# A fourth probability buffer, a deeper pair queue and later group tails in the attention stage of an adaLN transformer layer

## The diff under test

In the modulation, the row is accumulated in two PSUM tensors by turns, and the first matmul of a half waits for the row copy of the half before the last instead of for the last copy of the half before. In attention there are 4 probability buffers in place of 3, the queue holds 3 fronts in place of 2, the tail of a group is emitted after the front that follows its last back (or at the end of the head), and the tail of the second group broadcasts into bank 1 of `pacc` in place of bank 0.

```diff
--- before.py
+++ after.py
@@ -236,7 +236,7 @@
     s_out = es.enter_context(nc.semaphore("s_out"))
 
     mod_evac = {}
-    mod_state = {"t_prev": None, "s_prev": None}
+    mod_state = {"t_prev": None, "s_prev": None, "row_prev": None}
     misc = {}
 
     def emit_mod_half(mb, half, ring, pma, pmt):
@@ -244,8 +244,8 @@
             u = (mb * 2 + half) * 4 + dq
             sl0, buf0, ld0 = ring.push(d_wmodA[u, :, :])
             w0 = [ld0, misc["v_siluc"]]
-            if dq == 0 and mod_state["s_prev"] is not None:
-                w0.append(mod_state["s_prev"])
+            if dq == 0 and mod_state["row_prev"] is not None:
+                w0.append(mod_state["row_prev"])
             for dcl in range(4):
                 em.op("tensor",
                       lambda t, b=buf0, dcl=dcl, dq=dq: t.matmul(
@@ -259,6 +259,8 @@
         if mod_state["t_prev"] is not None:
             wv.append(mod_state["t_prev"])
         sev = em.op("scalar", lambda s: s.copy(rowm[0:1, 0:512], pma), waits=wv, inc=True)
+        mod_state["row_prev"] = mod_state.get("row_cur")
+        mod_state["row_cur"] = sev
         sev2 = sev
         for j in range(4):
             mc = mb * 8 + half * 4 + j
@@ -433,6 +435,7 @@
     p_rs = es1.enter_context(nc.psum_tensor("p_rs", [1, 128], F32))
     p_rq = es1.enter_context(nc.psum_tensor("p_rq", [1, 128], F32))
     p_ma = es1.enter_context(nc.psum_tensor("p_ma", [1, 512], F32))
+    p_ma2 = es1.enter_context(nc.psum_tensor("p_ma2", [1, 512], F32))
     p_mt = es1.enter_context(nc.psum_tensor("p_mt", [128, 1], F32))
     p_bc1 = es1.enter_context(nc.psum_tensor("p_bc1", [128, 512], F32))
     ringB = Ring(em, es1, "rB", 4, 2048, BF16)
@@ -459,7 +462,9 @@
 
     if SUB1 >= 1:
         for mbh in range(10):
-            emit_mod_half(mbh // 2, mbh % 2, ringB, p_ma[0:1, 0:512], p_mt[:, :])
+            emit_mod_half(mbh // 2, mbh % 2,
+                          ringB, (p_ma if mbh % 2 == 0 else p_ma2)[0:1, 0:512],
+                          p_mt[:, :])
         v_ca1 = em.op("vector", lambda v: v.tensor_scalar_add(ca1[:, :], mod_sb[:, 16:32],
                                                               1.0),
                       waits=[mod_evac[31]], inc=True)
@@ -485,7 +490,7 @@
         x_free[slot] = v_h
         if s_idx < 14 and SUB1 >= 1:
             emit_mod_half((10 + s_idx) // 2, (10 + s_idx) % 2, ringB,
-                          p_ma[0:1, 0:512], p_mt[:, :])
+                          (p_ma if s_idx % 2 == 0 else p_ma2)[0:1, 0:512], p_mt[:, :])
     if SUB1 >= 1 and PHASES >= 2:
         emit_clamp(32, gacl)
 
@@ -507,7 +512,7 @@
     vfm = es2.enter_context(nc.sbuf_tensor("vfm", [128, 2048], BF16))
     vtok = es2.enter_context(nc.sbuf_tensor("vtok", [128, 2048], BF16))
     q_sb = es2.enter_context(nc.sbuf_tensor("q_sb", [128, 1024], BF16))
-    pt_sb = [es2.enter_context(nc.sbuf_tensor(f"pt{i}", [128, 1024], BF16)) for i in range(3)]
+    pt_sb = [es2.enter_context(nc.sbuf_tensor(f"pt{i}", [128, 1024], BF16)) for i in range(4)]
     negm_b = es2.enter_context(nc.sbuf_tensor("negm_b", [128, 512], BF16))
     rl_b = es2.enter_context(nc.sbuf_tensor("rl_b", [128, 512], BF16))
     m4 = es2.enter_context(nc.sbuf_tensor("m4", [128, 8], F32))
@@ -521,7 +526,7 @@
     g = {"pacc": [None, None], "pst": [None, None], "ptv": [None, None],
          "plr": None, "pz": None, "negm": None, "rl": None, "rowa2": None,
          "k": None, "v": None, "vt": None, "q": None, "pp": [None, None],
-         "ptsb": [None, None, None], "zread": None}
+         "ptsb": [None, None, None, None], "zread": None}
 
     def proj_quarters(dst_sb, w_units, n_q, moving_fn, evac_scale, prev_use, qtr_base=0):
         last = None
@@ -614,7 +619,7 @@
     def emit_pair_front(h, grp, R, p, negm_row, negm_done, vtok_done):
         tca, tcb = 2 * p, 2 * p + 1
         pr = pair_rot[0] % 2
-        pti = pt_rot[0] % 3
+        pti = pt_rot[0] % 4
         pair_rot[0] += 1
         pt_rot[0] += 1
         ptens = pstp if pr == 0 else pacc
@@ -785,15 +790,16 @@
                           waits=w_rc + [g["ngrow" + str(grp)]], inc=True)
             em.drain("vector")
             g["plr"] = v_rec
-            w_rl = [v_rec, g["pacc"][0]]
+            bk = grp
+            w_rl = [v_rec, g["pacc"][bk]]
             if g["rl"] is not None:
                 w_rl.append(g["rl"])
             if g["pp"][1] is not None:
                 w_rl.append(g["pp"][1])
-            g_rl = emit_bcast(nrow[:, :], rl_b[:, :], pacc[:, 0:512], waits=w_rl,
-                              bf=True)
+            g_rl = emit_bcast(nrow[:, :], rl_b[:, :],
+                              pacc[:, bk * 512:bk * 512 + 512], waits=w_rl, bf=True)
             g["pp"][1] = g_rl
-            g["pacc"][0] = g_rl
+            g["pacc"][bk] = g_rl
             g["rowa2"] = g_rl
             g["ngrow" + str(grp)] = g_rl
             v_z = em.op("vector",
@@ -806,11 +812,18 @@
             g["rl"] = v_z
             g["zlast"] = v_z
 
+        tail_due = []
+
         def pop_back():
             (grp0, R0, nrow0, ctx) = pend_q.pop(0)
             t_av = emit_pair_back(ctx, R0, vt_last)
             if not any(e[0] == grp0 for e in pend_q):
                 g["ngrow" + str(grp0)] = em.mark("tensor")
+                tail_due.append((grp0, t_av, nrow0))
+
+        def flush_tails():
+            while tail_due:
+                (grp0, t_av, nrow0) = tail_due.pop(0)
                 grp_tail(grp0, t_av, nrow0)
 
         for grp in range(2):
@@ -839,10 +852,12 @@
             for p in range(R // 2):
                 ctx = emit_pair_front(h, grp, R, p, nrow[:, :], s_ng, vt_last)
                 pend_q.append((grp, R, nrow, ctx))
-                while len(pend_q) > 2:
+                flush_tails()
+                while len(pend_q) > 3:
                     pop_back()
         while pend_q:
             pop_back()
+        flush_tails()
         g["k"] = em.mark("tensor")
         g["v"] = em.mark("tensor")
         g["vt"] = em.mark("tensor")
```

## The computation

```python
mod = (_silu(L0_c) @ L0_wmod).reshape(L0_c.shape[0], 6, 1, -1)
sa, ca, ga, sb, cb, gb = (mod[:, 0], mod[:, 1], mod[:, 2], mod[:, 3], mod[:, 4], mod[:, 5])
ga = (2 * (ga >= 0) - 1) * jnp.maximum(jnp.abs(ga), 0.25)
gb = (2 * (gb >= 0) - 1) * jnp.maximum(jnp.abs(gb), 0.25)
h = _layernorm(x) * (1 + ca) + sa
x = x + ga * attn(h)      # 16 heads of 128, causal softmax over 2048 tokens, output projection
h = _layernorm(x) * (1 + cb) + sb
x = x + gb * ffn(h)       # 8 experts, top 2, and a gated shared expert
# attn, per head:
scores = jnp.einsum('bhse,bhme->bhsm', q, k) * scale
pattern = jax.nn.softmax(jnp.where(causal, -1e9, scores), axis=-1)
z = jnp.einsum('bhsm,bhme->bhse', pattern, v)
```

## The kernel as it stood

| | us |
|---|---|
| time, 2 runs | 4298.85 and 4585.23 (median 4442.04) |
| profiled execution, its own time | 4297.97 |
| its span (slowest core) | 4296.4 |
| TensorE matmul busy | 3449.6 (80%) |
| VectorE busy | 1183.3 (28%) |
| ScalarE busy | 673.5 (16%) |
| mean granted TensorE clock, over the 8 cores | 0.834 to 0.839 |

### Its profile

One profiled execution on the slowest core, in us unless ns is written; L12 is line 12 of the kernel. 1 busy time (PEld: TensorE's weight loads), 2 busy tenths in 40 slices (PEclk: granted clock), 3 DMA queues, 4 the chain that ended last, 5 costly groups with the idle time before them and its releaser, 6 DMA issues. The chain is left out here.

```text
span 4296.4 us, 46988 instructions; the slowest of 8 cores (4282.5 to 4296.4 us)
## 1 busy us (share of the span) xinstructions
PE 3449.6 (80%) x14133; PEld 1369.5 (32%) x14394; DVE 1183.3 (28%) x2423; ACT 673.5 (16%) x1120; POOL 469.1 (11%) x891
## 2 busy tenths in 40 slices
PE   3544487777777787777779439999999999999997
PEld 0122222222222222222224214444444444444443
DVE  0144422222222223222222531221222312212222
ACT  0133222222222222222220310000000000000000
POOL 1100000000000000000001002121221211212211
PEclk8566678777778778777779669999999999999998
DMA  9888400001101111111113006455554554544544
GB/s 204 141 147 147 84 15 15 15 15 15 15 15 15 15 15 15 15 15 15 15 15 59 15 6 95 66 78 71 74 77 73 74 81 72 79 69 74 79 70 117
DMA packets 128933, 246.57 MB, mean 57 GB/s; under 512 B 15681, under 2 KB 56770, under 8 KB 126402
## 3 DMA queue, kind: packets, MB, share of 16 engines
q0 software_dynamic: 125824, 209.92, 33.1%
q1 hardware_dynamic: 2882, 33.63, 2.4%
HBM read 444.94 MB, written 8.39 MB: 106 GB/s over the span
## 5 line engine op out<-in xcount | busy, mean ns | idle before, releaser
L538 PE MATMUL pacc<-h_full,rA 128*128 128x512 bf16 x2512 | 593.2, 394 | 40.0 <-DMA rA<-wk 20.1
L1211 PE MATMUL pdn<-ysb,rD 128*128 128x512 bf16 x2510 | 565.6, 386 | 16.2 <-DVE ysb L1155 10.9
L1101 PE MATMUL px<-h,rA 128*128 128x512 bf16 x2508 | 564.6, 380 | 3.9 <-ACT comb L327 1.2
L1126 PE MATMUL px<-h,rA 128*128 128x512 bf16 x2508 | 562.2, 379 | 2.7
L538 PEld LDWEIGHTS pacc<-h_full,rA 128*128 128x128 bf16 x2560 | 256.1, 101 | 364.3 <-issue 91.9
L1143 DVE TENSOR_TENSOR ysb<-x1s,px 128x1024 bf16<-128x1024 bf16 x80 | 97.7, 1221 | 960.4 <-PE px L1126 960.4
L1211 PEld LDWEIGHTS pdn<-ysb,rD 128*128 128x128 bf16 x2560 | 253.3, 99 | 327.1 <-issue 35.8
L1101 PEld LDWEIGHTS px<-h,rA 128*128 128x128 bf16 x2560 | 251.1, 98 | 304.9 <-issue 4.6
L1126 PEld LDWEIGHTS px<-h,rA 128*128 128x128 bf16 x2560 | 250.4, 98 | 302.1
L1221 DVE SCALAR_TENSOR_TENSOR x_own<-pdn,gbcl,x_own 128x512 f32<-128x512 f32 x320 | 240.3, 751 | 341.7 <-PE pdn L1211 341.7
L1115 ACT ACTIVATE x1s<-px 128x1024 bf16<-128x1024 f32 x80 | 81.9, 1024 | 1479.8 <-PE px L1101 1479.8
(11 more groups left out here) (149 smaller groups left out, 2421.0 us busy)
## 6 DMA issues: line engine op xcount, KB each, us to landing
rB<-wmodA POOLq DMA_DIRECT2D x96, 512.0 KB, 10.0
rA<-wg POOLq DMA_DIRECT2D x128, 256.0 KB, 4.9
rA<-wu POOLq DMA_DIRECT2D x128, 256.0 KB, 5.0
rD<-wd POOLq DMA_DIRECT2D x256, 128.0 KB, 5.6
xl<-ximg SPq DMA_DIRECT2D x16, 1024.0 KB, 12.2
rA<-wk POOLq DMA_DIRECT2D x32, 256.0 KB, 5.4
rA<-wq POOLq DMA_DIRECT2D x32, 256.0 KB, 4.8
rA<-wv POOLq DMA_DIRECT2D x32, 256.0 KB, 4.7
```

The costliest lines, as they stand in the source:

```text
L538: t.matmul(pacc[:, bank * 512:bank * 512 + 512], ub[:, (dc % 8) * 128:(dc % 8) * 128 + 128], moving_fn(dc, qtr), start=(dc == 0), stop=(dc ...
L1101: lambda t, ub=ub, dc=dc, half=half: t.matmul(px1[:, half * 512:half * 512 + 512], ub[:, (dc % 8) * 128:(dc % 8) * 128 + 128], h2[:, dc * ...
L1126: lambda t, ub=ub, dc=dc, half=half: t.matmul(px3[:, half * 512:half * 512 + 512], ub[:, (dc % 8) * 128:(dc % 8) * 128 + 128], h2[:, dc * ...
L1211: t.matmul(pdn[rot][:, :], ub[:, dloc * 128:dloc * 128 + 128], ysb[:, hc * 1024 + th * 512: hc * 1024 + th * 512 + 512], start=(hc == 0), ...
```

## Expected

The prediction took TensorE to bound the attention stage, idle at fixed points of each head; 51 us of waits plus about 24 us from the clock, together 75 us off 4298.85 us, gave 4225 us, range 4165 to 4280.

## Measured

Run time stayed within half a per cent, down by 0.37%.

The changed kernel is 0.4% faster: the ratio to the kernel before is 0.9963, with a 95% interval of 0.9952 to 0.9975, where 4225 us (a ratio of about 0.983) was forecast. Its median over 13 runs is 4288.74 us, that of the kernel before over 12 runs 4358.5 us. The kernel before took 4298.85 to 4304.16 us and the changed one 4282.1 to 4288.89 us, some 16 us less.

The account below looks back on a forecast made before the run.

Parts of the forecast that it names:

- The count of idle time: Attention stage, TensorE's waits at fixed points of each of 16 heads: 16 + 18 + 17 = 51 us less.
- 16 at the first tail: First group's tail: one more front hides 1.9 of 4.16 us, some 0.9 us come back; net 1.0 us a head, 16 us.
- 18 for the copy of `rl_b`: Second group's tail: bank 1 in place of bank 0 removes the wait before the next head's K projection, 18 us.
- 17 for the masks: Masks of the last pairs: the last front comes one back earlier, about 1.07 us; about 17 of 37.6 us go.
- The step that failed: TensorE's clock around the first tail: a shorter gap may raise it earlier or keep it up; 1.5 us a head, about 24 us.
- The slow side: Attention: delayed broadcast waits for the new front's exponential, and shifted gaps delay the clock's rise; gain eaten, about 4310 us.

## Looking back

### Why the prediction was wrong

The main cause of the small gain is the delay of the first tail. A front is the score matmuls of a pair of key tiles, a back its sum and value matmuls, and the tail of a group the reciprocal of its sums, the broadcast of that and the scaling of z; TensorE waits for the reciprocal. Delayed behind one more front, it leaves less idle time, but TensorE's clock, which is low when the tail begins (53 of 128 heads) or falls in its gap (the other 75), then stays low until the second group's fronts are nearly through: 20.2 us a head between the two reciprocals, 12.8 us before the change. With the tails emitted at once and the rest of the change kept, that stretch is 10.5 us and the kernel takes 4227 to 4230 us, a ratio of 0.984, in place of 0.996. The two kernels differ by 55 us in the attention stage: the delay saves 32 us of idle time and 8 us of work at full clock, and puts 190 us more matmul time at the low clock (523.4 to 713.8 us), which costs 95 us.

- **The count of idle time was right.** It gave 51 us off TensorE's waits (16 at the first tail, 18 for the copy of `rl_b`, 17 for the masks). Measured were 56 us of idle time, 354.3 to 298.3 us. By the waits of the slowest cores, which sum to 59 us, the first tail gave 11 us and not 16 (22 less in waits for the reciprocal, 11 more in waits for `z_all`). The front was to hide 1.9 us of each wait, its length at the low clock; where the clock is high it is 1.07 us long. `rl_b` gave its 18 us, and the masks 30 us. The forecast for the masks took a back at the high clock, 1.07 us; at the low clock it is 1.9 us long and covers more. With the tails at once, where the clock is high in most heads, the masks gave 19 us (37.6 to 18.3 us), near the 17 us forecast.
- **The step that failed is the clock.** It said that "a shorter gap may let it rise earlier, or keep it from falling", worth 24 us. The runs showed the opposite: matmul time at the low clock rose from 621.8 to 713.8 us, a loss of 46 us. The shorter gap (3.09 us and 0.68 us in place of 4.16 us) did not keep the clock up, and it came back later: 22.7 us after the start of the first reciprocal in the median head, 12.5 us before the change. The sign of this term was wrong, and with it the 75 us forecast became 14 us in the stage and 16 us in the kernel's time.
- **The slow side was named, and half of it came true.** The prediction had said that the gain is eaten (4310 us) if the broadcast waits for the exponential of the delayed front, with which it shares a PSUM tensor, and if the moved gaps delay the rise of the clock. The clock did so, though less than that: some 4286 us. The other half did not happen: the broadcast waited last for the reciprocal, in all 32 waits (111.4 us).
- **What told it before the run, had it been looked for:** half of the stage's time (845 of 1738 us) was at the low clock. A forecast that takes away idle time and treats the clock as a small bonus cannot be nearer than that term allows, and here one reordered tail swung it by 95 us.
- **Filling the gap** of the first tail with 10 matmuls without use made the changed kernel faster, 4251.93 us in the one run there is, which no account of waits gives. With 8 such matmuls ahead of every head the difference between the two orders stayed at 64 us (4323 and 4259 us), so it stands when work is added. But the clock fell as long after the reciprocal's start as without them (median 2.3 us), so a part of the place of the gap against the clock's own changes is not ruled out.
- **The order is not the whole of it.** With the tails at once the clock was back early only where it was high when the tail began (106 of 128 heads, 7.3 us low). In the other 22 heads it stayed low for 26.0 us, against 19.7 us in such heads of the changed kernel. So the gain of that order hangs on most heads being of the first kind.
- **What stays open is why the clock stays low** for 15 us and more of matmuls without a wait in the one order and comes back after 7 us in the other. It isn't the sum matmuls with one column: with 128 columns of ones in them the stretch was still 19.9 us. A rival that no run tried is the other thin matmul, the one with 1 row with which a front subtracts the row maximum, and the traces point at it. In the last 2 us before the clock rose between the reciprocals, 1-row matmuls took 7% of the matmul time in the changed kernel, against 25% from behind the gap up to then; with the tails at once it was 5% against 33%, with the wide sums 1% against 25%, and in the kernel before, least clearly, 18% against 29%. In the head looked at the rise came as the fronts ran out and only backs, which have no such matmul, were left. A run with these matmuls made otherwise would settle it.

The Trainium skill, on its page "TensorE: Matmul & The Clock Gate", Part 1, says that the throttled state is the default and that "activity releases the throttle"; in "HAM oscillation — how this bites in real kernels" it says that waits between bursts of matmuls bring the low clock back. The second agrees with these traces: the clock fell in a gap of the tail in every head looked at of the changed kernel and of its variants. The first agrees with most heads of the kernel with the tails at once (high again after 7 us) and does not account for the changed one, where 15 us of matmuls without a wait did not release it; there the measurement decides.

### What to carry to other kernels

Where TensorE spends much of a stage at its low clock, count three things for each variant and not one: idle time, work, and matmul time at the low clock; a reordering can win the first and lose more in the third. Try the parts of such a change one by one: here the longer queue, the fourth buffer and the other bank are worth 1.6% together, and the delayed tail takes three quarters of it back (0.4% is left). And a gap that can't be removed is best judged by how soon the clock is back behind it, read from windows, and not by its length.

### What the runs showed of the hardware that was not expected

- The granted clock stayed at 1.2 GHz for 20.5 us, with a busy time of 18.2 us in it and over 15 us of matmuls without a wait, while in another order of the same instructions it was back at 2.4 GHz after 7.0 us with a busy time of 4.6 us. So it was in most heads of that order; where the clock was low before the tail (22 of 128), it stayed low for 26.0 us.
- Changing between matmuls of different form costs TensorE time at either clock: a pair of 512-column matmuls takes 0.94 us where the next pair is of another form and 0.85 us where it is not, at 1.2 GHz, and 0.54 against 0.43 us at 2.4 GHz. Giving the sums 128 columns in place of 1 thus made the same number of matmuls cheaper: the attention stage took 51 us less than in the changed kernel, 21 us by less work at full clock and 29 us by the clock.
